# A cross-attention and expert kernel: five steps of a tile's schedule change their place

**Profiler page.** How to read it: one execution, slowest core, us unless ns; L and a number is a source line. 1 busy time by engine, 2 the same in 40 slices (tenths; PEclk the granted TensorE clock), 3 DMA queues, 4 the chain that set the end, 5 groups by cost and what they waited for, 6 DMA issues and landing times.

```text
span 819.0 us, 16047 instructions
## 1 busy us (share of the span) xinstructions
PE 728.0 (89%) x4790; PEld 580.3 (71%) x4791; DVE 484.7 (59%) x1522; ACT 243.3 (30%) x772; POOL 270.8 (33%) x329
## 2 busy tenths in 40 slices
PE   0969989987898999999997789999999998999996
PEld 0558777774568777788783577777777776888884
DVE  6445666663256776777752834444444465777775
ACT  0035554443015445544440122222222240000000
POOL 5222333331222232232311599907300033222221
PEclk9989999998799999999998999999999998999998
DMA  9450111210033010103005427635233313222232
GB/s 339 151 182 16 40 39 39 65 41 26 32 107 104 15 42 26 40 29 128 27 26 176 149 90 214 221 102 180 102 102 102 102 52 103 72 82 77 90 96 71
DMA packets 39489, 75.73 MB, mean 92 GB/s; under 512 B 7632, under 2 KB 13776, under 8 KB 38928
## 3 DMA queue, kind: packets, MB, share of 16 engines
q1 hardware_dynamic: 26688, 40.27, 15.2%
q0 software_dynamic: 7568, 25.43, 9.6%
q10 hardware_dynamic: 5184, 9.44, 3.1%
HBM read 48.65 MB, written 26.48 MB: 92 GB/s over the span
## 4 chain that ended last, share of the span: by engine, by line
PE 69%; DVE 13%; issue 6%; ACT 6%; DMA 2%; POOL 1%; SPq 1%; DVEq 0%; ACTq 0%; POOLq 0%
PE s_ps L907 13%; PE s_ps L943 10%; PE o_ps L839 9%; PE m_ps L777 5%; PE o_ps L960 5%; PE s_ps L770 4%; PE p_ps L829 4%; PE m_ps L927 4%; PE o_ps L927 3%; ACT probs L1005 3%; PE s_ps L801 3%; PE m_ps L705 2%; PE m_ps L813 2%; PE p_ps L705 2%; PE s_ps L705 1%
## 5 line engine op out<-in xcount | busy, mean ns | idle before, releaser
L839 PE MATMUL o_ps<-bias_v,p_sb 128*128 128x96 f32 (+2 forms) x768 | 104.8, 283 | 2.4 <-DVE p_sb L1215 1.2
L907 PE MATMUL s_ps<-big_r,q_r 128*128 x432 | 103.4, 395 | 1.2 <-DVE q_r L1378 1.2
L839 PEld LDWEIGHTS o_ps<-bias_v,p_sb 128*128 128x128 f32 x768 | 97.5, 199 | 6.9 <-DVE p_sb L1215 3.2
L1005 ACT ACTIVATE probs<-probs,neg_max 128x128 f32<-128x128 f32 (+1 forms) x192 | 81.5, 428 | 51.3 <-DVE neg_max L1211 51.2
L907 PEld LDWEIGHTS s_ps<-big_r,q_r 128*128 128x128 f32 x432 | 79.8, 188 | 23.4 <-issue 7.5
L943 PE MATMUL s_ps<-big_r,q_r 128*128 128x512 f32 x336 | 83.4, 406 | 2.6 <-DVE big_r L1307 1.9
L943 PEld LDWEIGHTS s_ps<-big_r,q_r 128*128 128x128 f32 x336 | 64.4, 195 | 17.0 <-DVE big_r L1307 2.7
L1009 ACT COPY p_sb<-p_ps 128x512 f32<-128x512 f32 x64 | 37.3, 583 | 125.3 <-PE p_ps L829 124.2
L636 POOL DMA_INDIRECT expert_in<-h_sb,slot_u x32 | 32.8, 1026 | 118.3 <-DVE slot_u L1263 112.5
L777 PE MATMUL m_ps<-big,o_t 128*128 128x512 f32 x128 | 66.5, 659 | 2.3 <-ACT o_t L996 2.3
L770 PE MATMUL s_ps<-x_t,big 128*128 128x128 f32 x512 | 62.7, 279 | 1.5 <-ACT x_t L993 1.4
(11 more groups left out here) (215 smaller groups left out, 1345.2 us busy)
## 6 DMA issues: line engine op xcount, KB each, us to landing
expert_out<-probs ACTq DMA_DIRECT2D x36, 256.0 KB, 2.0
big<-in_L_ffn_routed_w_dram SPq DMA_DIRECT2D x12, 512.0 KB, 7.3
big<-in_L_ffn_routed_w_dram POOLq DMA_DIRECT2D x12, 512.0 KB, 5.7
x_sb<-expert_in SPq DMA_DIRECT2D x19, 256.0 KB, 2.6
xn<-expert_in SPq DMA_DIRECT2D x19, 256.0 KB, 2.9
x_sb<-in_x_dram SPq DMA_DIRECT2D x17, 256.0 KB, 2.6
big<-in_mask_BxSxS_bk_dram SPq DMA_DIRECT2D x4, 1024.0 KB, 8.9
out_dram<-acc SPq DMA_DIRECT2D x16, 256.0 KB, 2.0
```

The source lines that it names most:

```text
L839: ins = nc.tensor.matmul(o_ps[:, h * DH:h * DH + cols], p_sb[n % 2][:, k * P:(k + 1) * P], vals[width][:, tile_k * D + h * DH:tile_k * D + ...
L907: ins = nc.tensor.matmul(bank[k], row_part[k][i][:, c * P:(c + 1) * P], big_r[:, ds(at[k] + (ring_at[j] + c * 2 * F), 2 * F)], start=c == ...
L1005: nc.scalar.activation(p, p, ACT.Exp, bias=neg_max[:, h:h + 1], scale=-1.0, accum_out=row_sum[:, h:h + 1]).then_inc(exp_ok, 1)
```

**Timings so far.**

- time, median of 3 runs: 815.42 us (814.51 to 816.83)
- profiled execution: its own time: 820.73 us
- its span: 819.0 us
- mean granted TensorE clock: 0.968
- busy: PE, PEld, DVE, ACT, POOL: 728.0, 580.3, 484.7, 243.3, 270.8 us
- a steady tile of batch 0 (113.76 to 132.66 us): 18.90 us, PE 16.96, DVE 13.21, ACT 10.07, POOL 7.35
- a steady tile of batch 1 (313.83 to 338.43 us): 24.60 us, PE 22.77, DVE 17.72, ACT 12.11, POOL 7.96
- chain that ended last, by engine: PE 69%, DVE 13%, issue 6%, ACT 6%, DMA 2%

**Task.**

```python
x = x + xattn(layernorm(x), ctx, ctx, mask)      # B=2, TQ=1024, TK=2048, D=512, 16 heads of 32
x = x + ffn(layernorm(x))                        # 8 routed experts, top 2, and 2 shared; F=256

def xattn(x_q, x_k, x_v, attn_mask):             # True in the mask hides a key
    Q, K, V = x_q @ Wq.T + bq, x_k @ Wk.T + bk, x_v @ Wv.T + bv     # by heads
    scores = where(attn_mask, -inf, Q @ K.T * scale)
    return softmax(scores) @ V @ Wo.T + bo

def ffn(x):
    topk_vals, topk_idx = top_k(x @ router_w + router_b, 2)
    gates = softmax(the two values)
    return sum(gate * expert(x)) + sum(shared(x))   # silu(x @ w1) * (x @ w3) @ w2
```

**Change tried.** Only the order of the steps changes. In ONE, "new o_norm" goes ahead of "after x_turn" and "old rank", and "after q_cast 0" ahead of "next exp 3", "next p_turn 1", "after mask" and "next sums". In TWO, "old h_turn" goes ahead of "next exp 0", and "next p_turn 2" ahead of the first two parts of the output projection and "next max 5".

```diff
     ONE: """next scores 0, start clock 12, new pv 0, new p_turn 2, old o_add, next max 0, new pv 1, new p_turn 3, old h_norm,
-            old h_turn, next max 1, next max 2, new pv 2, next exp 0, next max 3, old router, new pv 3, after x_turn,
-            next p_turn 0, next exp 1, after q_proj 0, old rank, new o_norm, after q_proj 1, next exp 2, new o_turn, after q_proj 2,
-            after q_proj 3, next exp 3, next p_turn 1, after mask, next sums, after q_cast 0,
+            old h_turn, next max 1, next max 2, new pv 2, next exp 0, next max 3, old router, new pv 3, new o_norm, after x_turn,
+            next p_turn 0, next exp 1, after q_proj 0, old rank, after q_proj 1, next exp 2, new o_turn, after q_proj 2,
+            after q_proj 3, after q_cast 0, next exp 3, next p_turn 1, after mask, next sums,
             new o_proj 0, new o_proj 1, new o_proj 2, new o_proj 3, last o_add, last h_norm, last clock 12""",
-    TWO: """next scores 0, start clock 12, new pv 4, next max 0, new p_turn 6, next max 1, next exp 0, old h_turn, new pv 5,
+    TWO: """next scores 0, start clock 12, new pv 4, next max 0, new p_turn 6, next max 1, old h_turn, next exp 0, new pv 5,
             next exp 1, next max 2, next max 3, old router, new p_turn 7, new pv 6, next exp 2, new pv 7, next exp 3, new o_norm,
-            old rank, next scores 1, next p_turn 0, next p_turn 1, new o_turn, next max 4, next exp 4, next pv 0, new o_proj 0,
-            new o_proj 1, next max 5, next p_turn 2, next exp 5, next pv 1, next max 6, next max 7, next exp 6, after x_turn,
+            old rank, next scores 1, next p_turn 0, next p_turn 1, new o_turn, next max 4, next exp 4, next pv 0, next p_turn 2,
+            new o_proj 0, new o_proj 1, next max 5, next exp 5, next pv 1, next max 6, next max 7, next exp 6, after x_turn,
             new o_proj 2, new o_proj 3, next exp 7, new o_add, next p_turn 3, next pv 2, after q_proj 0, after q_proj 1, next sums,
```

**Forecast.** TensorE was taken to bound the attention stage; batch 0 (7 + 6.5 - 2 = 11.5 us) and batch 1 (8.5 us) give 20 us, less 1 us for new waits: 815.4 to 796.5 us, between 791 and 805.

**After the run.** The kernel with the change takes 793.01 us (median, 787.81 to 800.8), the one before, timed beside it, 816.12 us (814.51 to 820.91). That is 25.6 us less (0.0314 of 816.12), with an interval of 19.8 to 31.4 us; the medians, which take in all runs, differ by 23.1 us. The profiled execution took 791.82 us, its span is 790.1 us.

A forecast was written before the change was run, and what follows sets the result against it.

The forecast's parts named there:

- TensorE's waits as the whole of the gain: Attention stage: only TensorE's remaining waits can be won, 11.5 us in batch 0 and 8.5 us in batch 1, together 20 us.
- 1 us for new waits: Whole kernel: 1 us taken off the 20 us gain for new waits, giving 815.4 to 796.5 us.
- The clock as a risk on the other side: Attention stage: tighter packing lowers TensorE's clock in ten more tiles, costing 17 us; with 4 us new waits, 818 us; slower 0.03.
- Batch 0, why the queries were late: Steady tile of batch 0: queries stand behind late-starting sums, scores start 0.9 us after PE is free; rounding first removes this.
- Batch 0, each wait counted by itself: Batch 0: 7 us from the queries plus 6.5 us from the output, less 2 us for h, sum 11.5 us.
- The new wait of 0.3 us for h: Batch 0: the old tile's LayerNorm starts later, so the turn of h waits about 0.3 us, 2 us over the batch.
- Batch 1: Batch 1: maxima ending about 1 us earlier give 7 us, the earlier copy of h 1.5 us; sum 8.5 us.
- the wait for the last maximum: Batch 1: the turn of x waits 9.7 us in seven tiles; turning chunk 2 first wins 7 us.
- the earlier copy of h: Batch 1: copying h earlier takes 1.5 of the 2.0 us wait ahead of the router.
- The range: Whole kernel: between 791 and 805 us; faster by over 0.3% 0.93, within 0.3% 0.04, slower 0.03.

**Why the prediction was right in its direction and short in its size.**

The forecast was 796.5 us, about 19 us less (815.4 less 19 is 796.4). The measured median is 793.01 us, and by the ratio, taken against the kernel timed beside it, 25.6 us are gained (interval 19.8 to 31.4 us). The main cause of the measured gain is that TensorE, which bounds the attention stage, waits less: its idle time in the profiled span fell from 91.0 to 72.9 us, 18.1 us. The second cause is that TensorE was granted a higher clock, 0.979 on average against 0.968: its busy time fell from 728.0 to 717.2 us with the same matmuls.

- **TensorE's waits as the whole of the gain.** This was the step that failed: the sum held the waits and nothing else. Its 20 us, less 1 us for new waits, meet the 18.1 us of idle time that went (10.8 us up to the start of batch 1, where 11.5 were forecast, and 7.3 us in batch 1, where 8.5 were). The missing term is the busy time of 10.8 us. Most of it is clock: by the mean clocks, the lower level cost the equal of 26.2 us at full clock before (0.032 of 819.0) and of 16.6 us after (0.021 of 790.1), 9.6 us less, if TensorE was at work in all of it.
- **The clock as a risk on the other side.** The prediction feared that a tighter schedule is granted a lower clock. The opposite was seen. Before, two steady tiles of batch 0 took 20.5 and 20.7 us at a mean clock of 0.92; after, none does, in two profiles. Filling TensorE's waits ahead of the scores with matmuls on constants, with no wait removed, raised the mean clock from between 0.959 and 0.974 to between 0.980 and 0.986, and the time fell by 8.8 us (ratio 0.9892, 0.983 to 0.9953). The Trainium skill, TensorE: Matmul & The Clock Gate, Part 1, says that the lower clock is the default and that TensorE's activity releases it; these runs agree. The trace of before already showed it: behind a 3.8 us wait the tile ran at 0.82. Which steady tile is hit stays open: with the normalisation alone moved three were, with the queries' rounding alone moved none, though TensorE still waited 1.7 us in each (0.80 us for the output, 0.88 us for h).
- **Batch 0, why the queries were late.** The prediction put it down to the queries' place behind sums that start late, after the last exponential. The wait was sized rightly (7 us forecast, 8.9 to 1.8 us measured, the first tile's 3.8 to 1.8 us), but its cause was half told. VectorE's last operation of the sums lasted 1.67 us instead of 0.17, as long as GpSimd's addition of bo ran beside it. With that addition ahead of GpSimd's scatters and no step of the order moved, a steady tile of batch 0 fell from 18.90 to 18.02 us.
- **Batch 0, each wait counted by itself.** The sum took 7 us for the queries and 6.5 us for the output as if each could be had alone. With the queries' rounding moved alone a steady tile took 19.02 us, nothing gained: the wait for the queries went as forecast, but the rounding now stalled for 2.21 us beside the addition, which pushed back the LayerNorm behind it, and a wait of 0.88 us for the normalised h came in its place (5.0 us in all instead of 1.1). With the addition moved as well that wait was back at 1.1 us and the tile took 18.04 us. With the normalisation alone it took 18.46 us, 0.44 us less. With both it took 17.35 us, 1.55 us less, because GpSimd's work then falls on the sums, which are by then off the chain. The total held only because both moves were made together, and the working did not know of the stall that makes it so: that part is luck. The new wait of 0.3 us for h came as forecast (1.1 to 2.7 us in all); that one wait for ScalarE's copy of the output grew from 0.8 to 1.2 us was not foreseen.
- **Batch 1.** The forecast was 8.5 us, and the stretch shortened by 9.0 us, of which 7.3 us are idle time: a tile fell from 24.60 to 23.03 us. The turn of the third block of probabilities ahead of the output projection cut the wait for the last maximum from 9.7 to 4.3 us, 5.4 instead of 7 us; the earlier copy of h took its wait away altogether, 2.0 us instead of 1.5. With the changes for batch 1 alone the kernel gained 9.9 us (ratio 0.988, 0.982 to 0.9941); its two moves were not tried apart.
- **The range.** 791 to 805 us holds the median of 793.01 us but not 25.6 us off the 815.42 us, which is 789.8 us; a clock that could only cost made the low end too high.

How much of the gain is clock in an average run stays open in part. The profiles give at most 10.8 us; about 1.1 us of it is not clock, as a full-clock tile of batch 0 also shows 16.78 instead of 16.96 us, six times. Runs at a like mean clock (0.967 to 0.970) took 819.7, 820.5 and 820.7 us before and 794.2, 800.8 and 803.0 us after, some 21 us apart on average, though not all on the same chip. By this estimate the waits alone give about what was forecast, and the rest comes with the clock.

**What to carry to other kernels.**

Where TensorE bounds a stage, a wait removed can be worth more than its length if the clock sags behind it: read the granted clock of the tiles behind the waits, and add the term. Look at VectorE operations that last several times longer than their like in other tiles before blaming the order, and see what GpSimd does beside them; a reordering can move such a stall onto the chain as well as off it. Two waits on one chain are tried together, since each alone may give little or nothing.

**What the runs showed of the hardware.**

- GpSimd held VectorE up. The last operation of the sums (L1223), 16 elements a partition, took 0.17 us where it met no such work and 1.66 to 1.82 us where it met GpSimd's addition and the small copies ahead of it in batch 0; the rounding, 128x512 from SBUF to SBUF, took 0.43 us and 1.70 to 2.22 us. Each ended with that addition or within 0.3 us of it. GpSimd was not held up: its addition took 1.26 to 1.28 us either way in the steady tiles. The bias addition to the queries (L1193), which reads PSUM, was never stretched: 0.68 to 0.69 us, also where it ran beside the same addition. The Trainium skill, SBUF — State Buffer, "SBUF: two separate sides", says that the two engines share a pair of ports as an exclusive lock for a whole instruction, for VectorE operations with two SBUF inputs (against a GpSimd operation that reads SBUF) or in a two-port mode; the traces agree, as the operation that reads PSUM went on, and show further that the stalled operation sat out a block of several GpSimd instructions (L639, L640, L623), not one.
- TensorE was granted one of two clock levels, 2.4 GHz or half of that. With waits of 0.8 and 0.9 us in a tile of 18.9 us, some tiles of batch 0 had a stretch at the lower level and others had none; a tile hit so took about 1.7 us longer. Over the runs of one kernel, the one before, the mean clock ranged from 0.955 to 0.974, and the time with it from 827.1 to 815.3 us.
